# Second attention: first scores placed in the tail of the feed-forward, smaller root steps, a later wait, an earlier split of x

**Profiler page.** How to read it: one execution, slowest core, us unless ns; L and a number is a source line. 1 busy time by engine, 2 the same in 40 slices (tenths; PEclk the granted TensorE clock), 3 DMA queues, 4 the chain that set the end, 5 groups by cost and what they waited for, 6 DMA issues and landing times.

```text
span 1108.7 us, 17399 instructions
## 1 busy us (share of the span) xinstructions
PE 1008.2 (91%) x5820; PEld 775.7 (70%) x5828; DVE 695.7 (63%) x1479; ACT 609.1 (55%) x2001; POOL 373.7 (34%) x446
## 2 busy tenths in 40 slices
PE   4799999998999899688879999998879998799998
PEld 2577777876778788456668999985636656577775
DVE  3478778863686511657767446547677877766646
ACT  2576766766322111678565554544468997554442
POOL 2555554553654420483233111210131223740000
PEclk9999999999999999899999999999989999899899
DMA  9100110011000000400050000000020000000000
GB/s 318 42 20 32 42 37 25 20 31 46 3 1 1 1 1 1 190 1 1 11 224 1 1 1 1 1 4 25 1 111 2 1 3 1 1 1 1 20 1 20
DMA packets 14695, 34.47 MB, mean 31 GB/s; under 512 B 4112, under 2 KB 7824, under 8 KB 13840
## 3 DMA queue, kind: packets, MB, share of 16 engines
q1 hardware_dynamic: 14608, 33.35, 8.6%
HBM read 32.30 MB, written 1.05 MB: 30 GB/s over the span
## 4 chain that ended last, share of the span: by engine, by line
PE 74%; DVE 13%; ACT 6%; POOL 3%; issue 2%; DMA 1%; DVEq 0%; SPq 0%; ACTq 0%; POOLq 0%
PE bank L834 8%; PE bank L931 6%; PE bank L732 5%; PE bank L899 5%; PE bank L867 4%; PE bank L660 4%; PE bank L618 4%; PE bank L1079 4%; PE bank L700 3%; PE bank L1095 3%; PE bank L744 2%; PE bank L638 2%; PE bank L710 2%; PE bank L589 2%; PE bank L674 2%
## 5 line engine op out<-in xcount | busy, mean ns | idle before, releaser
L1537 ACT ACTIVATE S<-bank,n_max 128x128 f32<-128x128 f32 (+1 forms) x320 | 113.0, 439 | 6.3 <-DVE n_max L2450 6.3
L1537 ACT ACTIVATION_READ_ACCUMULATOR S<-bank,n_max 128x1 f32 x320 | 87.1, 281 | 0.0
L2450 DVE TENSOR_REDUCE n_max<-bank 128x4 f32<-128x512 f32 (+1 forms) x96 | 60.0, 654 | 36.8 <-PE bank L1079 36.3
L1668 POOL TENSOR_TENSOR S<-S,row_sum 128x512 f32<-128x512 f32 x32 | 33.3, 1041 | 136.3 <-DVE row_sum L1862 136.3
L1392 ACT ACTIVATE S<-bank 128x512 f32<-128x512 f32 x32 | 19.1, 598 | 95.6 <-PE bank L834 95.5
L1696 POOL TENSOR_TENSOR H<-A,consts 128x448 f32<-128x448 f32 (+1 forms) x32 | 31.7, 995 | 110.2 <-PE bank L1079 74.6
L1862 DVE TENSOR_TENSOR S<-bank,S 128x512 f32<-128x512 f32 x32 | 22.1, 690 | 69.8 <-PE bank L834 68.5
L732 PE MATMUL bank<-A,H 128*128 128x256 f32 x256 | 61.1, 381 | 2.9 <-DVE H L2096 2.9
L1348 ACT ACTIVATE S<-bank,neg_max 128x128 f32<-128x128 f32 x128 | 45.3, 366 | 29.6 <-DVE neg_max L1866 29.2
L660 PE MATMUL bank<-A,H 128*128 128x256 f32 x256 | 60.7, 380 | 0.7 <-ACT H L1266 0.7
L1095 PEld LDWEIGHTS bank<-consts,S 128*128 128x128 f32 (+1 forms) x328 | 36.5, 143 | 34.8 <-issue 20.0
(11 more groups left out here) (354 smaller groups left out, 2978.9 us busy)
## 6 DMA issues: line engine op xcount, KB each, us to landing
Bw<-in_L_wo SPq DMA_DIRECT2D x2, 2048.0 KB, 14.9
Bw<-in_moe_w SPq DMA_DIRECT2D x1, 3072.0 KB, 13.8
A<-in_moe_w SPq DMA_DIRECT2D x1, 2992.0 KB, 9.7
Bw<-in_L_wqT SPq DMA_DIRECT2D x1, 2048.0 KB, 7.6
A<-in_L_wq SPq DMA_DIRECT2D x1, 1536.0 KB, 9.7
x_sb<-in_x SPq DMA_DIRECT2D x2, 512.0 KB, 11.7
Bw<-in_L_wvT SPq DMA_DIRECT2D x1, 1024.0 KB, 11.6
R<-in_ff_gate SPq DMA_DIRECT2D x4, 256.0 KB
```

Source lines behind the costliest of these rows:

```text
L1537: e = nc.scalar.activation(p[:, cols], bank[na.s_bank[gi]][:, cols], ACT.Exp, bias=n_max[:, slot, 4 * j + u:4 * j + u + 1], accum_out=tota ...
L2450: nc.vector.tensor_reduce(top, sc, AX, ALU.max, negate=True).then_inc(n_nb, 1)
```

**Timings so far.**

| what | value |
|---|---|
| median of 3 runs | 1113.24 us |
| profiled execution: time; span of the core | 1110.5 us; 1108.7 us |
| mean granted clock of TensorE | 0.979 |
| TensorE matmul busy | 1008.2 us (91%) |
| VectorE busy | 695.7 us (63%) |
| ScalarE busy | 609.1 us (55%) |
| GpSimd busy | 373.7 us (34%) |
| chain that ended last: TensorE, VectorE, ScalarE, GpSimd | 74%, 13%, 6%, 3% |

**Reference program.**

```python
def _L0_ffn_ref(x, ...):
    gate = jnp.einsum('th,nh->tn', xt, Wg)
    up = jnp.einsum('th,nh->tn', xt, Wu)
    gelu = jnp.tanh(0.7978845608028654 * (gate + 0.044715 * gate ** 3)) * gate * 0.5 + gate * 0.5
    out = jnp.einsum('tn,hn->th', gelu * up, Wd)
...
def _L1_xattn_ref(x, y, ...):
    def _ln(t, w, b):
        m = jnp.mean(t, axis=-1, keepdims=True)
        v = jnp.var(t, axis=-1, keepdims=True)
        return (t - m) * jax.lax.rsqrt(v + EPS) * w + b
    ...
    k_dca = _ln(kv_dca[:, :, 0], kn_dca_w, kn_dca_b)
    q = _ln((x @ Wq + bq).reshape(b, s1, H, HD), qn_w, qn_b)
    k = _ln(kv[..., :HD], kn_w, kn_b)
    ctx = _attn(qT, k.transpose(0, 2, 1, 3), v.transpose(0, 2, 1, 3))
    ctx_dca = _attn(qT, k_dca.transpose(0, 2, 1, 3), v_dca.transpose(0, 2, 1, 3))
    return (ctx + DCA_WEIGHT * ctx_dca) @ Wo + bo
...
def _L1_ffn_ref(input1, input2, scale, scale1):
    q1 = (input1 * scale).astype(FP8)
    q2 = (input2 * scale1).astype(FP8)
...
x = x + jnp.tanh(g_ffn[0]) * _L0_ffn_ref(_layernorm(x, axis=-1), ...)
x = x + jnp.tanh(g_xattn[1]) * _L1_xattn_ref(_layernorm(x, axis=-1), ctx_1024, ...)
x = x + jnp.tanh(g_ffn[1]) * _L1_ffn_ref(_layernorm(x, axis=-1), ...)
```

**Change tried.** On TensorE, the scores of the attention's first two units are issued among the last three down products of the second half's feed-forward (`before_at`), with their PSUM banks swapped; the wait for the feed-forward's residual moves from the third unit to the fourth. On VectorE, the residual, its statistics and the centring of the second half move two units later, and the quantising of the fp8 weights moves from the end of stage 2 to the first tile of stage 3. On GpSimd, the roots of the query tokens are taken for one batch at a time, and the output bias of the first half is added ahead of the loop. The transposes of x for the second half's feed-forward move one tile earlier. Projections and roots of later batches move by three units or more.

```diff
--- before.py
+++ after.py
@@ -87,11 +87,12 @@
         self.finish_at = {self.first[t] + U - 1 + FINISH_LAG: t for t in range(B)}
         self.turn_at = {self.first[t] - (2 if s == 2 else 3): t for t in range(2, B)}
         if s == 2:
-            self.residual_at, self.spread_at, self.rstd_at, self.centre_at = 0, 0, 1, 1
-            self.x_at = {2: (1, 0), 3: (1, 1), 26: (2, 0), 28: (2, 1)}
-            self.project_at = {5: 2, 8: 3}
-            self.token_at = {5: [(2, 0)], 6: [(2, 1)], 8: [(3, 0)], 9: [(3, 1)]}
-            self.root_at = {6: 2, 9: 3}
+            self.residual_at, self.spread_at, self.rstd_at, self.centre_at = 2, 2, 3, 3
+            self.x_at = {5: (1, 0), 6: (1, 1), 26: (2, 0), 28: (2, 1)}
+            self.project_at = {8: 2, 11: 3}
+            self.token_at = {8: [(2, 0)], 9: [(2, 1)], 11: [(3, 0)], 12: [(3, 1)]}
+            self.root_at = {9: 4, 11: 5, 13: 6, 15: 7}
+            self.before_at = {0: 2, 1: 1}
             self.turn_back_at = None
         else:
             self.residual_at, self.spread_at, self.rstd_at, self.centre_at = 1, 1, 2, 3
@@ -99,6 +100,7 @@
             self.project_at = {8: 2, 10: 3}
             self.token_at = {8: [(2, 0)], 9: [(2, 1)], 10: [(3, 0)], 11: [(3, 1)]}
             self.root_at = {}
+            self.before_at = {}
             self.turn_back_at = 0
         self.slots = {}
         for t in range(B):
@@ -110,14 +112,15 @@
                 self.slots[self.first[t] + 2] = t, "dca", [(0, 4, at + 4)]
         self.last = max(self.slots)
 
-        self.s_bank, self.pt_bank, self.np_slot = {}, {}, {}
+        self.s_bank, self.pt_bank, self.np_slot, self.slot_of = {}, {}, {}, {}
         self.s_before, self.pt_before, self.np_before = {}, {}, {}
         held = ({}, {}, {})
         late = 0
         for v in sorted(self.slots):
             late += 1
             for j, (g, k, gi) in enumerate(self.slots[v][2]):
-                self.s_bank[gi] = ((1, 3) if late % 2 else (0, 2))[j]
+                self.s_bank[gi] = ((1, 3) if (late + (s == 2)) % 2 else (0, 2))[j]
+                self.slot_of[gi] = v
                 self.pt_bank[gi] = 6 if late > 1 and (late + j) % 2 else 4
                 self.np_slot[gi] = min(range(8), key=lambda i: held[2].get(i, -1))
                 for taken, where, before in zip(held, (self.s_bank, self.pt_bank, self.np_slot),
@@ -415,6 +418,8 @@
 
         def turn_bank(n, f):
 
+            if (n, f) == (5, 1):
+                return 3
             if n in (5, 6, 13, 14):
                 return 7
             if n == 3:
@@ -850,10 +855,10 @@
                         if i % 4 == 1 and i > 1:
                             turn_k_pair(i // 4 - 1)
                         dca(i)
-                        if i == size - 1:
+                        if i == size - 2:
                             pe.wait_ge(c_v, B)
                             transpose_x(n + 1, 0)
-                        if i == size:
+                        if i == size - 1:
                             pe.wait_ge(xT_cp[1], 2 * s + 1)
                             transpose_x(n + 1, 1)
                     m = i - DOWN_LAG
@@ -1037,8 +1042,13 @@
                             pe.wait_ge(xT_cp[c], 2 * s + (2 if c == 0 else 0) + turned)
                     finished([t for at, t in na.finish_at.items() if at < v])
 
+                def bank_users(bank_index, at):
+
+                    users = [gi for gi, i in na.s_bank.items() if i == bank_index]
+                    return (max(gi for gi in users if na.slot_of[gi] < at), min(gi for gi in users if na.slot_of[gi] > at))
+
                 def turn(t, v):
-                    pe.wait_ge(n_tok, (na.batch_base + t) // 2 + 1)
+                    pe.wait_ge(n_tok, t + 1 if s == 2 else B + t // 2 + 1)
                     out = na.batch_base + sum(na.out_at(u) <= v for u in range(B))
                     if out:
                         pe.wait_ge(n_otc, out)
@@ -1067,6 +1077,9 @@
                     for g, k, gi in steps:
                         if na.s_before[gi] is not None:
                             pe.wait_ge(n_ex, na.s_before[gi] + 1)
+                        for at, (m, half) in na.x_at.items():
+                            if turn_bank(n + m, half) == na.s_bank[gi] == 3 and gi == bank_users(3, at)[1]:
+                                pe.wait_ge(xT_cp[(n + m) % 2], 2 * ((n + m) // 2) + half + 1)
                         dst = bank[na.s_bank[gi]]
                         if f == "dca":
                             for ff in range(2):
@@ -1149,14 +1162,21 @@
                 run(3 if s == 2 else 2)
                 pe.wait_ge(n_qT, na.batch_base + 1)
                 turn(1, -1)
-                for _ in beside:
-                    pass
+                if s == 2:
+                    run(23)
+                else:
+                    for _ in beside:
+                        pass
                 for v in range(na.last + FINISH_LAG + 2):
+                    if s == 2 and v < 2:
+                        pe.wait_ge(g_act, FFN_BASE[n - 1] + len(TILES[1]) - 1 + v)
+                        pe.wait_ge(h_done, FFN_BASE[n - 1] + len(TILES[1]) - 1 + v)
                     if v in na.slots:
                         scores(*na.slots[v])
+                    run(na.before_at.get(v, 0))
                     if v == na.turn_back_at:
                         turn_back(n - 1)
-                    if v == TURN_LAG:
+                    if v == TURN_LAG + 1:
                         pe.wait_ge(resid_done[1], 2 * s)
                     if v - TURN_LAG in na.slots:
                         t, f, steps = na.slots[v - TURN_LAG]
@@ -1171,7 +1191,10 @@
                             spread_scales(t)
                     if v in na.x_at:
                         m, f = na.x_at[v]
-                        shared_free(v)
+                        if turn_bank(n + m, f) == 7:
+                            shared_free(v)
+                        else:
+                            pe.wait_ge(n_ex, bank_users(3, v)[0] + 1)
                         transpose_x(n + m, f)
                     if v in na.finish_at:
                         shared_free(v)
@@ -1398,9 +1421,9 @@
                             nc.scalar.activation(kT_all[:, 2 * a:2 * a + 2, :, :],
                                                  bank[5][:, :].rearrange("p (b f k) -> p b f k", b=2, f=2),
                                                  ACT.Copy).then_inc(c_kT, 1)
+                        if i == len(tiles) - 2:
+                            copy_xT(3, 0)
                         if i == len(tiles) - 1:
-                            copy_xT(3, 0)
-                        if i == len(tiles):
                             copy_xT(3, 1)
                             high_x(3)
                     yield
@@ -1737,17 +1760,19 @@
                         pool.wait_ge(t_var, a)
                     nc.gpsimd.tensor_tensor(q_tmp[2][a], q_tok[a], q_tok[a], ALU.mult).then_inc(t_sq, 1)
 
-                def token_roots(a):
-
-                    pool.wait_ge(t_var, a + 1)
-                    root, q = q_ss[:, 1, :], q_tok[a].rearrange("p (h d) -> p h d", d=16)
-                    if a:
-                        pool.wait_ge(n_tok, a)
-                    nc.gpsimd.tensor_tensor(root, q_ss[:, 0, :], minus_half.broadcast_to([P, 32]), ALU.pow)\
+                def token_roots(t):
+
+                    pool.wait_ge(t_var, t // 2 + 1)
+                    own = slice(t % 2 * 16, t % 2 * 16 + 16)
+                    root = q_ss[:, 1, own]
+                    q = q_tok[t // 2][:, t % 2 * D:(t % 2 + 1) * D].rearrange("p (h d) -> p h d", d=16)
+                    if t:
+                        pool.wait_ge(n_tok, t)
+                    nc.gpsimd.tensor_tensor(root, q_ss[:, 0, own], minus_half.broadcast_to([P, 16]), ALU.pow)\
                         .then_inc(g_chain, 1)
                     chained[0] += 1
                     pool.wait_ge(g_chain, chained[0])
-                    nc.gpsimd.tensor_tensor(q, q, broadcast(root, [P, 32, 16]), ALU.mult).then_inc(n_tok, 1)
+                    nc.gpsimd.tensor_tensor(q, q, broadcast(root, [P, 16, 16]), ALU.mult).then_inc(n_tok, 1)
 
                 if s == 2:
                     pool.wait_ge(w8_ready, 1)
@@ -1763,7 +1788,9 @@
                 if s == 2:
                     for a in range(2):
                         token_squares(a)
-                        token_roots(a)
+                        token_roots(2 * a)
+                        token_roots(2 * a + 1)
+                    add_bias(0)
                 for v in range(na.last + FINISH_LAG + 4):
                     if v == na.rstd_at:
                         row_rstd(1, CB, B)
@@ -1795,8 +1822,10 @@
                                 spread_k(t, f)
                             if v == used + OUT_LAG + 1:
                                 pad_v(t, f)
-                    if v in (1, na.centre_at + 1):
-                        add_bias(int(v > 1))
```

(12 more changed lines are left out.)

**Forecast.** TensorE was taken as the busiest engine, idling at two seams. About 3.6 us lost in the first and about 11 us gained in the second: net about 7 us off 1113.24, so 1106 us, range 1098 to 1113.

**Outcome.** The kernel now needs 0.79% more time.

The changed kernel took 1124.32 us (median of 22 runs, 1117.13 to 1128.76) beside 1113.8 us for the kernel before (22 runs, 1107.9 to 1125.11). The ratio is 1.0079, 95% interval 1.0054 to 1.0104: slower by under one per cent, where 7 us fewer were forecast.

What follows compares the result with a forecast made beforehand.

Steps and rivals of the forecast that it cites:

- The key pair's wait: First seam, between the feed-forward halves: TensorE's 3.28 us wait behind VectorE's quantising; moving the quantising gives some 2.8 us back.
- The new wait behind it: First seam: TensorE's transposes wait about 6.4 us for GpSimd's root and the centring; net about 3.6 us lost there.
- The early start: Second attention: first scores ahead of three feed-forward tiles of 5.18 us, so exponentials start about 5 us sooner.
- The later residual and the bias: Second attention: VectorE's residual comes later and the bias no longer runs on GpSimd beside the centring; 2 to 3 us more.
- The roots: Attention's loop: roots halved and spread over units; batches of 11.8, 11.8 and 11.3 us lose 1 to 1.5 us each.
- The other side that the prediction named: Attention: later projections and roots make TensorE wait and eat the early start; only the first seam's loss stays, about 1117 us.

**Why the prediction was wrong.**

The prediction was 1106 us, with about 3.6 us lost between the two feed-forward stages and about 11 us gained in the attention. The measured kernel took 1.0079 of the time before. The main cause: the gain that was forecast for the attention's later batches came out as a loss. The three intervals between the first scores of batches 2 to 5, 11.8, 11.8 and 11.2 us before, were each to become 1 to 1.5 us shorter, 3 to 4.5 us in all; they became 15.4, 12.1 and 16.4 us, 9.1 us lost. That is some 13 of the 17 us between forecast and result; by the profiles 2 to 3 us more lie in the seam between the feed-forward stages, and 2 to 3 in the early start and the later residual together.

**The key pair's wait.** TensorE waited for the last pair of keys, behind VectorE's quantising. Forecast: 2.8 us back once that moves. Measured: stage 3 started 2.9 us sooner, and the wait fell from 3.28 to 0.41 us. Right.

**The new wait behind it.** Forecast: 6.4 us for TensorE's transposes of the first half, since GpSimd's queue opens with a wait for the quantised weights. Measured: 6.74 us, with memset, spreads and root in the forecast order. The mechanism was right, the size too small, since the sum had no term for the clock: for 10.2 us TensorE's granted clock was 0.50 (1.2 GHz) where it had been 1.00 (2.4 GHz) up to the wait. The transposes, six gate and up products and the projections behind the wait took 8.67 us on the chain, where they took 5.72. With the quantising put back in its old place the way from stage 3 to the first scores was 72.6 us instead of 81.4, so wait and clock cost 8.8 us there, and the seam as a whole 5.9 us where 3.6 were forecast. The Trainium skill, "TensorE: Matmul & The Clock Gate", section "What's actually happening", says that the default state is throttled and activity releases it; the trace agrees, with the half clock behind a 6.74 us wait and the full clock back with dense products after it. Putting the quantising back returned only 3.4 us in all, because TensorE, with its other transposes already issued, then waited 3.76 us for the key pair and lost the clock there.

**The early start** of the first two units' scores. Forecast: 5 us. Measured: first scores 4.3 to 5.2 us sooner wherever the new wait was absent. Yet with the early scores alone put into the kernel before, the interval from batch 0 to 1 grew from 12.4 to 17.3 us and nothing was left: VectorE waited 4.51 us for the last down product, and the second batch's maxima stand behind residual, statistics and centring. Together with the later residual the start does carry: with the quantising put back, batch 2 started 97.5 us after stage 3 did, 5.1 us sooner than before.

**The later residual and the bias.** Forecast: 2 to 3 us more, from VectorE's centring without GpSimd's bias beside it. The centring fell from 4.39 to 2.61 us; the first two intervals together fell from 25.7 to 24.9 us, so 0.8 us is all that came on top.

**The roots.** This is the step that failed. It took the roots of the query tokens on GpSimd, halved (2.90 us of pow measured, 5.42 before) and spread over the units, for a gain in every later interval, and did not ask what they stand next to once they move. Between batches 2 and 4 the roots did leave the chain of waits, yet no interval got shorter. Projections and roots come three units and more later, so the root of batch 5 falls between batches 4 and 5 and stands ahead of the value padding on GpSimd, and VectorE's sum for the next pair waits for it, since the pairs share a buffer. The interval was 16.4 us; with the quantising back and a second buffer for the sums 13.6 us; with the roots behind the padding as well 12.4 us, still over the 11.2 before.

**From batch 2 to 3** 3.6 us were lost that no step foresaw. TensorE was busy 14.04 of 15.4 us there, 10.44 of 11.8 before, at a granted clock of 0.82 instead of 1.00. Before, the half clock lay mostly in the first two intervals (0.80 over them), where TensorE waited anyway; after the change it lies also where TensorE itself is the limit. The interval is 14.9 to 15.8 us in every kernel with the moved order and 11.8 with the early scores alone, so the moved order brings it. Of TensorE's 3.6 us more, 0.66 us are four transposes of x that came there; nearly all the rest is the same products at the lower clock. Yet the clock alone doesn't set the interval: over the kernels with the moved order it was 14.9 us at a clock of 0.85 and 0.89, and 15.4 to 15.8 us at 0.81 and 0.82. No such kernel had the full clock there, so how much is the clock, and how much the order with the shared bank of the transposes, stays open.

The other side that the prediction named, later projections and roots eating the early start so that about 1117 us result, is what happened between batches 4 and 5, where 5.2 us were lost; the 3.6 us between batches 2 and 3 and the seam's larger loss came on top.

**What to carry to other kernels.**

Before an early start is priced, follow the chain to the second batch: if that waits for something else, the first batch is only early. When a step moves later, look in its new place at what stands behind it in the same engine's queue and at every buffer it reads; a step cut in half can still be the one that others wait for. A wait on TensorE long enough to drop its clock is dearer than its length, here 8.8 us for a wait of 6.74.

**What the runs showed of the hardware.**

- A pow on GpSimd took 5.42 us for 128x32 elements, 2.90 us for 128x16 and 1.01 us for 128x4: close to in proportion to the elements of a row.
- VectorE's centring of four tiles of 128x256 took 1.38 us beside two small copies on GpSimd (0.65 us together) and 3.44 us with a GpSimd memset and two spreads beside it. The Trainium skill, "SBUF — State Buffer", section "Who interferes with whom", says that VectorE's second port pair is shared with GpSimd and that a tensor_scalar can take it; the trace agrees with a centring 2.5 times as long.
- The stages from the third attention to the last feed-forward, the same instructions in all kernels, took 369.8 to 372.5 us at a granted clock of 0.97 or 0.98 in three of the eight profiles and 377.6 to 379.1 us at 0.95 in the five others, the changed kernel among these. A later start alone doesn't bring the low clock: they took 370.4 us when they began at 565.7 us, 377.6 at 563.7 and 369.8 at 568.4. What does is open.
